# Gate logits of a gated linear attention block: whole-depth 32-column tiles against half-depth 64x64 tiles whose halves VectorE adds

### What does this kernel compute?

```python
x = x + attn(layernorm(x), Wq, Wk, Wv, Wo, Wa, ba)      # x: 4 x 2048 x 512, float32
x = x + (layernorm(x) @ CB.T) * (SCB / 127) + bias
# attn: 16 heads of 64
q = elu(x @ Wq) + 1;  k = elu(x @ Wk) + 1;  v = x @ Wv
a = sigmoid(x @ Wa + ba + 2.0)                           # one decay per token and head
S = a_t * S + k_t v_t^T;  z = a_t * z + k_t;  out_t = (q_t S) / (q_t z + 1e-6)
return out @ Wo
```

### What does the change do?

Wa is padded to 64 columns rather than 32. Each gate matmul takes half of the contraction's partitions (64) and all 128 tokens of a chunk; the result of the lower half goes to one PSUM bank and that of the upper half to the other, chunk c in partitions 64c to 64c+63. VectorE copies the one bank out and adds the other to it. All gate tiles become 128 x 128 instead of 128 x 64, with a scan for each stretch. The decays are stored per chunk in head-major rows, four stores instead of five. The gate product stands ahead of `within(0)` instead of behind it.

```diff
-        wa = sb("wa", [128, KT, GR])
+        wa = sb("wa", [128, KT, L])
...
-        logits = sb("logits", [128, L])
+        logits = sb("logits", [128, C])
...
-        ZC = 512 - L
+        ZC = 512 - C
...
-                    sp.dma_start(decay_rows[bass.ds(next_pair, 1), :].rearrange("o (g t) -> (o g) t", t=L),
-                                 aT[:, :]).then_inc(decay_stored, 16)
                     for c in range(2):
                         n = chunk_at(i + 1 + c)
-                        for a in range(2):
-                            g = GR * (2 * a + c)
-                            sp.dma_start(product_rows[bass.ds(n, 1), :].rearrange("o (h c) -> (o h) c", h=H)[:, L * a:L * a + L],
-                                         pT[g:g + H, :]).then_inc(decay_stored, 16)
-                    sp.wait_ge(decay_stored, p80[1])
+                        sp.dma_start(decay_rows[bass.ds(n, 1), :].rearrange("o (a h t) -> (o h) a t", a=2, h=H),
+                                     aT[L * c:L * c + H, :].rearrange("h (a t) -> h a t", a=2)).then_inc(decay_stored, 16)
+                        sp.dma_start(product_rows[bass.ds(n, 1), :].rearrange("o (h c) -> (o h) c", h=H),
+                                     pT[L * c:L * c + H, :]).then_inc(decay_stored, 16)
+                    sp.wait_ge(decay_stored, p64[1])
...
-            for g in range(0, 128, GR):
-                made = nc.vector.tensor_scalar(minus_ba[g:g + H, :], ba_c[g:g + H, :], -1.0, -SHIFT,
+            for c in range(2):
+                made = nc.vector.tensor_scalar(minus_ba[L * c:L * c + H, :], ba_c[L * c:L * c + H, :], -1.0, -SHIFT,
                                                ALU.mult, ALU.add)
...
-                def keep_logits():
+                def logit_sums():
 
                     dve.wait_ge(z_ready, pairs[1])
                     wait(dve, exp_z_ready, pairs[0])
-                    nc.vector.tensor_scalar(logits[:, :], DS[:, ZC:512], 1.0, None, ALU.mult).then_inc(logits_ready, 1)
+                    nc.vector.tensor_scalar(logits[:, :], DS[:, ZC:512], 1.0, None, ALU.mult).then_inc(half_ready, 1)
+                    dve.wait_ge(half_ready, pairs[1])
+                    nc.vector.tensor_tensor(logits[:, :], logits[:, :], DS[:, U + ZC:U + 512], ALU.add)\
+                        .then_inc(logits_ready, 1)
...
-                    nc.vector.tensor_tensor_scan(pT[:, :], aT[:, :], zeros[:, :], keep[:, bass.ds(pair + 1, 1)],
+                    nc.vector.tensor_tensor_scan(pT[:, 0:L], aT[:, 0:L], zeros[:, 0:L], keep[:, bass.ds(pair + 1, 1)],
+                                                 ALU.mult, ALU.add)
+                    nc.vector.tensor_tensor_scan(pT[:, L:C], aT[:, L:C], zeros[:, L:C], 1.0,
                                                  ALU.mult, ALU.add).then_inc(pT_ready, 1)
                     dve.wait_ge(pT_ready, pairs[1])
-                    nc.vector.memset(aT[:, 0:1], 0.0).then_inc(decay_ready, 1)
+                    nc.vector.memset(aT[:, 0:C:L], 0.0).then_inc(decay_ready, 1)
...
                     for kt in range(KT):
-                        for a in range(2):
-                            for c in range(2):
-                                g, t = GR * (2 * a + c), C * c + L * a
-                                made = nc.tensor.matmul(DS[g:g + GR, ZC:ZC + L], wa[:, kt, :], xT_in[:, kt, t:t + L],
-                                                        start=(kt == 0), stop=(kt == KT - 1))
+                        for c in range(2):
+                            for a in range(2):
+                                ps = slice(64 * a, 64 * a + 64)
+                                made = nc.tensor.matmul(DS[64 * c:64 * c + 64, U * a + ZC:U * a + 512], wa[ps, kt, :],
+                                                        xT_in[ps, kt, tokens(c)], start=(kt == 0), stop=(kt == KT - 1))
                     made.then_inc(z_ready, 1)
...
+                if b == 1 and exists(i + 1) and exists(i):
+                    gate_logits()
                 if exists(i - 1):
                     within(0)
-                if b == 1 and exists(i + 1) and exists(i):
-                    gate_logits()
```

More of the change, by code:

```diff
@@ L58, in gated_linear_attention_block @@
     HH = 2 * GH
-    GR = 32
     LN_EPS = 1e-5
@@ L70, in gated_linear_attention_block @@
     attn_rows = nc.dram_tensor("attn_rows", [NC * C, P], fp32).ap()
-    decay_rows = nc.dram_tensor("decay_rows", [NC // 2, 4 * GR * L], fp32).ap()
+    decay_rows = nc.dram_tensor("decay_rows", [NC, H * C], fp32).ap()
     product_rows = nc.dram_tensor("product_rows", [NC, H * C], fp32).ap()
@@ L155, in gated_linear_attention_block @@
         scale = eye8[:, :, :].rearrange("p h c -> p (h c)")
-        zeros = sb("zeros", [128, L])
+        zeros = sb("zeros", [128, C])
         keep = sb("keep", [128, NC // 2])
@@ L159, in gated_linear_attention_block @@
         minus_ba = sb("minus_ba", [128, 1])
-        logits = sb("logits", [128, L])
[L161 to L164, removed]
+        logits = sb("logits", [128, C])
+        exp_z = sb("exp_z", [128, C])
+        one_exp = sb("one_exp", [128, C])
+        aT = sb("aT", [128, C])
+        pT = sb("pT", [128, C])
         abc = sb("abc", [128, H * L])
@@ L276, in gated_linear_attention_block @@
         z_ready = sem("z_ready")
+        half_ready = sem("half_ready")
         logits_ready = sem("logits_ready")
@@ L375, in _ @@
                     sp.dma_start(wa_raw[:, :, :], Wa.rearrange("(k p) h -> p k h", p=128)).then_inc(small_loaded, 16)
-                    for g in range(4):
-                        sp.dma_start(ba_c[GR * g:GR * g + H, :], ba.rearrange("(h a) -> h a", a=1))\
+                    for c in range(2):
+                        sp.dma_start(ba_c[L * c:L * c + H, :], ba.rearrange("(h a) -> h a", a=1))\
                             .then_inc(small_loaded, 16)
@@ L447, in step, with spread_decays @@
                 p16 = counts(sp, pair, 16, (0,))
-                p80 = counts(sp, pair, 80, (1,))
-                this_pair, next_pair = chunk_at(pair), chunk_at(pair + 1)
+                p64 = counts(sp, pair, 64, (1,))
                 this, coming = chunk_at(i), chunk_at(i + 1)
-                def spread_decays(r, of_pair, c):
+                def spread_decays(r, n):
                     wait(sp, D_ready[r], one[0 - r])
                     for a in range(2):
-                        at = GR * L * (2 * a + c) + HH * L * r
+                        at = H * L * a + HH * L * r
                         sp.dma_start(abc[64 * a:64 * a + 64, HH * L * r:HH * L * (r + 1)],
-                                     decay_rows[bass.ds(of_pair, 1), at:at + HH * L].broadcast_to([64, HH * L]))\
+                                     decay_rows[bass.ds(n, 1), at:at + HH * L].broadcast_to([64, HH * L]))\
                             .then_inc(abc_loaded[r], 16)
@@ L521, in step @@
                 if exists(i):
-                    spread_decays(1, this_pair, b)
+                    spread_decays(1, this)
                 if b == 0 and exists(i + 1):
-                    spread_decays(0, this_pair, 1)
+                    spread_decays(0, coming)
                 if b == 1 and exists(i + 3) and exists(i):
@@ L544, in step @@
                         sp.wait_ge(w_lo_ready, KT)
-                    spread_decays(0, next_pair, 0)
+                    spread_decays(0, coming)
                     products(0, coming)
@@ L600, in _ @@
             pool.memset(minus_ba[:, :], -SHIFT)
-            pool.memset(wa[:, :, H:GR], 0.0)
+            pool.memset(wa[:, :, H:L], 0.0)
             for b in range(2):
@@ L607, in _ @@
             pool.wait_ge(blank, 3)
-            pool.memset(keep[0:GR, 0:NC // 2:CB_ // 2], 0.0)
+            pool.memset(keep[0:L, 0:NC // 2:CB_ // 2], 0.0)
             pool.affine_select(out=ident[:, :], in_=ident[:, :], compare_op=ALU.not_equal, fill=1.0,
@@ L888, in _ @@
             x_lo(1, 1, tiles_of(xT_bank(1)))
-            dve.wait_ge(small_loaded, 80)
+            dve.wait_ge(small_loaded, 48)
             nc.vector.tensor_scalar(wa[:, :, 0:H], wa_raw[:, :, :], 1.0, None, ALU.mult).then_inc(wa_ready, 1)
-            for g in range(0, 128, GR):
-                made = nc.vector.tensor_scalar(minus_ba[g:g + H, :], ba_c[g:g + H, :], -1.0, -SHIFT,
+            for c in range(2):
+                made = nc.vector.tensor_scalar(minus_ba[L * c:L * c + H, :], ba_c[L * c:L * c + H, :], -1.0, -SHIFT,
                                                ALU.mult, ALU.add)
@@ L943, in step @@
                 a64 = counts(dve, i, 64, (-3, -2))
-                p80 = counts(dve, pair, 80, (0,))
+                p64 = counts(dve, pair, 64, (0,))
                 first, second = isinstance(i, int) and i == -1, isinstance(i, int) and i == 0
@@ L1045, in decays @@
                     nc.vector.tensor_scalar(one_exp[:, :], exp_z[:, :], 1.0, None, ALU.add).then_inc(one_exp_ready, 1)
-                    wait(dve, decay_stored, p80[0])
```

(3 more changed lines are left out.)

### What does the profiler show before the change?

The page is one execution under the profiler, slowest core; times in us unless marked ns, Lnnn a source line. Parts: engine busy times, 40 slices in busy tenths (PEclk is TensorE's granted clock), DMA queues, the critical chain, the costliest instruction groups (busy, mean ns, idle before and its releaser), DMA issues.

```text
span 2033.4 us, 71084 instructions
## 1 busy us (share of the span) xinstructions
PE 2008.1 (99%) x28446; PEld 1735.9 (85%) x28446; DVE 1508.9 (74%) x2728; ACT 676.5 (33%) x1288; POOL 374.5 (18%) x368
## 2 busy tenths in 40 slices
PE   7999999999999999999999999999999999999998
PEld 6888888888889888888888888888788888888887
DVE  8778888888888787888887888887755555555555
ACT  5333433433433433433343333444211111111111
POOL 3221223212223222223221222220100000000000
PEclk9999999999999999999999999999999999999999
DMA  6333333333333333333333333343433333333332
GB/s 209 88 94 101 107 107 106 105 94 97 112 101 108 108 94 95 115 96 109 112 93 96 109 96 110 109 122 101 143 117 110 114 113 110 117 109 118 106 121 78
DMA packets 208228, 221.14 MB, mean 109 GB/s; under 512 B 36032, under 2 KB 150208, under 8 KB 208192
## 3 DMA queue, kind: packets, MB, share of 16 engines
q1 hardware_dynamic: 208192, 220.66, 35.6%
HBM read 168.59 MB, written 51.97 MB: 108 GB/s over the span
## 4 chain that ended last, share of the span: by engine, by line
PE 96%; DVE 1%; issue 1%; DMA 1%; SPq 0%; POOL 0%; ACT 0%; POOLq 0%; DVEq 0%
PE G L1269 52%; PE DS L1226 18%; PE NUM L1226 8%; PE NUM L1338 4%; PE SC L1391 3%; PE SC L1214 3%; PE DS L1370 3%; PE NUM L1352 3%; PE G L1214 2%; PE DS L1411 1%; DVE w_lo L874 0%; DMA norm_rows<-moments 0%; DMA product_rows<-pT 0%; DMA abc<-decay_rows 0%; DVE D L1060 0%
## 5 line engine op out<-in xcount | busy, mean ns | idle before, releaser
L1269 PE MATMUL G<-w_hi,xT_hi 128*128 128x512 f32 x1024 | 407.1, 398 | 1.3 <-DVE w_lo L874 1.3
L1269 PE MATMUL G<-w_lo,xT_hi 128*128 128x512 f32 x1024 | 399.9, 391 | 0.0
L1269 PE MATMUL G<-w_hi,xT_lo 128*128 128x512 f32 x1024 | 398.7, 389 | 0.0
L723 ACT ACTIVATE relu_t<-G 128x512 f32<-128x512 f32 x256 | 153.3, 599 | 474.4 <-PE G L1269 471.8
L1269 PE MATMUL G<-xT_hi,w_hi 128*128 128x256 f32 x1024 | 290.2, 283 | 0.2 <-DVE w_lo L874 0.2
L1269 PE MATMUL G<-xT_lo,w_hi 128*128 128x256 f32 x1024 | 289.8, 283 | 0.0
L1269 PE MATMUL G<-xT_hi,w_lo 128*128 128x256 f32 x1024 | 289.7, 283 | 0.0
L1269 PEld LDWEIGHTS G<-w_hi,xT_hi 128*128 128x128 f32 x1024 | 192.3, 188 | 43.1 <-DVE xT_lo L867 1.4
L1269 PEld LDWEIGHTS G<-w_hi,xT_lo 128*128 128x128 f32 x1024 | 192.3, 188 | 41.6
L1269 PEld LDWEIGHTS G<-w_lo,xT_hi 128*128 128x128 f32 x1024 | 192.6, 188 | 35.4
L1226 PE MATMUL DS<-w_hi 128*128 128x512 f32 x512 | 206.8, 404 | 0.3 <-DVE w_lo L912 0.3
(11 more groups left out here) (135 smaller groups left out, 3630.8 us busy)
## 6 DMA issues: line engine op xcount, KB each, us to landing
abc<-decay_rows SPq DMA_DIRECT2D x256, 128.0 KB, 3.2
pbc<-product_rows SPq DMA_DIRECT2D x256, 128.0 KB, 3.1
attn_rows<-attn SPq DMA_DIRECT2D x512, 64.0 KB, 2.0
at_rows<-attn_rows SPq DMA_DIRECT2D x64, 512.0 KB, 3.4
xt<-in_x SPq DMA_DIRECT2D x64, 256.0 KB, 3.0
x_in<-in_x SPq DMA_DIRECT2D x64, 256.0 KB, 3.5
out_rows<-xt SPq DMA_DIRECT2D x64, 256.0 KB, 2.0
xT_in<-in_xT SPq DMA_DIRECT2D x31, 512.0 KB, 4.3
```

The costliest lines, as they stand in the source:

```text
L723: act.activation(relu_t[buffer][:, :], bank[:, :], ACT.Relu)
L1269: made = nc.tensor.matmul(to, lhs, rhs, start=(n == 0), stop=(n == len(passes) - 1))
```

### How long did it take before?

| | |
|---|---|
| median of 3 runs | 2035.25 us (2032.31 to 2036.0) |
| profiled execution, its own time | 2035.25 us |
| its span in the profile | 2033.4 us |
| TensorE matmul (PE) busy | 2008.1 us, 99% |
| TensorE weight load (PEld) busy | 1735.9 us, 85% |
| VectorE (DVE) busy | 1508.9 us, 74% |
| ScalarE (ACT) busy | 676.5 us, 33% |
| GpSimd (POOL) busy | 374.5 us, 18% |
| chain that ended last | PE 96%, DVE 1%, issue 1%, DMA 1% |
| gate product, L1411, in that chain | PE DS L1411 1% |

### What did the forecast say?

TensorE, without idle time in the loop, was taken as the bound: 2035.25 before, plus 10.7 for the gate products of 31 pairs, plus 0.3 in the opening, about 2046 us, range 2039 to 2051.

### Did it help?

New time over old: 1.0055, so slower.

| | before | after |
|---|---|---|
| median | 2034.09 us (4 runs) | 2045.48 us (4 runs, 2043.9 to 2047.32) |
| ratio | 1 | 1.0055, 95% interval 1.0041 to 1.0068 |
| span of the profile | 2033.4 us | 2044.6 us |
| PE busy | 2008.1 us | 2019.9 us |
| DVE busy | 1508.9 us | 1539.7 us |

The account below looks back on a forecast made before the run.

Parts of the forecast that it names:

- The bound: Loop, 700 to 745 us: TensorE runs stage behind stage without idle time, so longer gate products are paid in full per pair.
- The price: Gate product on TensorE: eight rounds at 0.112 us, 0.90 to 0.95 against 0.58; 0.32 to 0.37 more, times 31 pairs.
- The order: Gate product ahead of the inner product in the loop: moves the inner product's results, not TensorE's sum; no added time.
- Small instructions bound by issue: Rival at the gate stage: 128 columns hide in issue and weight loads, 0.58 or 0.5 us, about 2034; faster 0.04, same 0.09.
- VectorE and the stores: Loop: VectorE gets 1.3 us more per pair, off the path behind a 1.93 us wait; nothing waits for four stores.
- The 0.3 us forecast for the opening: Opening, VectorE's chain on the path: 1 us more, less one store of 0.4 and two bias operations of 0.15.

### Why was the prediction right, and which half of the sum it did not see?

**The bound.** The prediction said that TensorE runs its stages without idle time and so pays every added stage time in full. Right: after the change TensorE's waits from 100 to 1385 us were one of 1.1 us, and its busy time rose by 11.8 us with a median that rose by 11.4 (2034.09 to 2045.48).

**The main cause.** It is the number of columns (tokens) that each gate instruction streams past its weights: 128 after, 64 before, with 32 instructions on four tiles side by side in both. With the changed kernel's gate instructions cut back to 64 columns, everything else kept, the kernel took 2035.78 us, 0.9994 of the kernel before. With 128 columns put into the old kernel it took 2049.86 us, 1.0069 of it. In the 64*64 shape the stage fell from 0.87 to 0.47 us, and in the 128*32 shape it rose from 0.58 to 1.01 us.

**The price.** Eight rounds of four instructions at 0.112 us, read from ten full-array instructions of 128 columns in the opening, gave 0.90 to 0.95 us for the new stage; it took 0.87 to 0.88. Against a forecast of 0.32 to 0.37 us more per pair stand 0.30 at one pair and 0.31 as the mean of 28 pairs, which would make 9.8 us over 31 pairs, with 10.7 forecast. Over the 30 pairs from the second gate stage to the last the profiles differ by 8.8 us (1317.4 and 1326.2). So a full-array row priced the packed tiles well here, and that 2046 us came out within 0.5 us of the measured 2045.48 is in part luck: about 3 us of the profiles' difference lie behind the last gate stage, where the forecast had nothing.

**The order.** "Putting the gates ahead of the inner product moves its results, not TensorE's sum" was wrong as a general step. In the old kernel the move alone cost 0.16 us per pair in the timeline (5.6 us over 30 pairs) and made the kernel 1.0037 of its time (1.0024 to 1.0051), with no wait of TensorE added. Under the changed kernel's 64*64 tiles the move is free: with the order put back there, 30 pairs took 1326.3 us against 1326.2. What differs is the shape of the tiles beside it. Once per pair TensorE runs delta(0) (a small product on 64*64 tiles), the inner product and the gates in either order, and then the large product on 128*128. A count of the shape changes along this stretch puts all six kernels in line; the last column is the mean time of a whole pair, over the 29 pairs from the third gate stage to the last:

| kernel | columns | shape changes | delta(0) to large product | whole pair |
|---|---|---|---|---|
| before | 64 | 2 | 1.67 us | 43.79 us |
| before, gates first | 64 | 3 | 1.83 us | 43.97 us |
| before, 128 columns | 128 | 2 | 2.10 us | 44.24 us |
| after, 64 columns | 64 | 1 | 1.56 us | 43.73 us |
| after | 128 | 1 | 1.97 us | 44.10 us |
| after, gates last | 128 | 1 | 1.96 us | 44.08 us |

By the stretch, a change of shape is worth 0.11 to 0.16 us and the columns 0.41 to 0.43. The whole pairs agree in direction but scatter more: 0.06 to 0.18 us for a change, 0.37 to 0.45 for the columns. So the change is two things: about 0.42 more for columns and about 0.12 less for one change of shape, together 0.30. The prediction took the old stage's 0.58 us as the cost of its columns. By the table about 0.12 of it was the handover to another shape (no run has this stage without one, so this is inferred), and the new stage was held against it without one. Both terms lie in the one difference of 0.58 and 0.90, which is why the sum came out well without the second term being seen. The Trainium skill, "TensorEngine Tiling (Array Packing)", section "Key Properties", says that changing the tiling mode drains TensorE while changing the tile does not. The traces agree that a change of shape costs time, 0.11 to 0.16 us here; the drain itself is not visible in them, as TensorE shows no idle time there.

**Small instructions bound by issue.** The strongest rival said that 128 columns might hide in issue and weight loads, leaving 2034 us. It fell: on the same 64*64 tiles twice the columns took 0.87 / 0.47 = 1.85 times the stage.

**VectorE and the stores.** The forecast was 1.3 us more per pair on VectorE, off the path; it was 1.0, and VectorE's idle time ahead of its next split fell from 1.93 to 0.83 us without reaching TensorE. The changed kernel with 64 columns kept all of it and took 0.9994 of the time before (0.9985 to 1.0004), so this work and the four stores don't make the loss. They are free to within some 0.05 us per pair: TensorE waited once between 100 and 1370 us, for 0.2 us, but a pair took 0.06 us less than before where the saved change of shape alone would give 0.11.

**Opening and end.** The 0.3 us forecast for the opening can't be told from the profile: the second gate stage began at 53.9 us before, 53.4 after, and between 51.9 and 55.0 in the other kernels. About 1.4 us of the profile's difference was the lower clock over a few of the last matmuls, which is not tied to the change, and 1.6 us more behind the last gate stage have no cause shown.

### What carries over to other kernels?

On a saturated TensorE, price a small-tile stage as the number of rounds (instructions divided by the tiles side by side) times the time of one instruction of that many columns; a full-array row of the same type and width served for that in this kernel. Here 64x64 tiles with 128 columns and 128x32 tiles with 64 columns are both four tiles side by side, so packing by halves of the contraction doubled the streamed columns for the same useful product. Then count the changes of tile shape along the engine's order, and put stages of the same shape side by side: the same move of one stage was free in one shape and cost 0.16 us per pair in the other, in a kernel that became 0.37% slower.

### What did the runs show of the hardware that was not expected?

A change of tile shape between two stages of small matmuls costs 0.11 to 0.16 us of TensorE's time, and no idle time shows for it: a 64*64 stage of 32 instructions of 65 columns occupies 0.47 to 0.49 us ahead of another 64*64 stage and 0.60 to 0.62 us ahead of a 128*32 or 128*128 one. With 128 columns it is 0.87 us ahead of a 64*64 stage and 1.01 ahead of a 128*128 one.
